# A graph layer and an attention layer in one kernel: norm 1's factor moved from the adjacency to the neighbour input, GpSimd's order around head 7, and the last batch's end in two parts

## The chip, the cores and the metric

The kernel runs on one core of a Trainium2 chip. The metric is the device time of one execution in microseconds, taken as the median of several runs. A core has five engines with an instruction queue each, which run side by side and meet only at semaphores: TensorE (PE, with its weight loads listed apart as PEld), VectorE (DVE), ScalarE (ACT), GpSimd (POOL) and SyncE (SP, which here only issues DMAs).

## What is computed

32 batches of a graph of 256 nodes with 256 features each. `adj` is a dense 256x256 matrix per batch. Cut to what matters:

```python
def gnn(x, adj, W):                       # first layer
    deg = sum(adj, axis=-1, keepdims=True)
    agg = adj @ x / maximum(deg, 1e-6)
    return relu(concat([x, agg], axis=2) @ W.T)

def attention(x, adj, ...):               # second layer, 8 heads of 32
    q, k, v = proj(Wq, bq), proj(Wk, bk), proj(Wv, bv)
    scores = (q @ k.T) * 32**-0.5 * (adj + adj)
    return (softmax(scores) @ v) @ Wo.T + bo

h = relu(layernorm(x))
x = x + gnn(h, adj, W)
h = relu(layernorm(x))
x = x + attention(h, adj, ...)
```

A layernorm is (x - mean) / sqrt(var + 1e-5). Below, its factor is 1/sqrt(var + 1e-5), one number per node.

## The kernel before, in words

**Number format.** The large products are exact to about 32 bits: each operand is kept as a high part in fp32r and a remainder (`_hi`, `_lo`), and a product is three matmuls (hi·hi, lo·hi, hi·lo). One 256x256x256 product is thus 12 matmuls of 128x128 by 256 columns. The high part is a copy that ScalarE makes; the remainder is a subtraction on VectorE.

**One batch.** It passes through these steps, with the tiles' names in the code:
- VectorE takes mean and variance of x (`first_statistics`), and GpSimd the factor of norm 1 (`first_factor`: `var1`, then `rstd1`, a [128, 2] tile that every batch writes anew). x comes transposed as well (`xt_sb`); VectorE takes the mean away (`centre`), and relu gives `h1t_hi` (ScalarE) and `h1t_lo` (VectorE). Since the factor is positive it comes behind relu and behind the product with the weights.
- PE multiplies `h1t` with the two halves of W: `self_product` and `neighbour_input`. The factor of norm 1 enters the self part in `self_copy` (ScalarE, two activations of 128x256 with `scale=rstd1`). On the neighbours' side the kernel before puts it into the adjacency: GpSimd multiplies the transposed adjacency in place with `rstd1` (`adjacency_scaled`) and splits it into `at_hi` and `at_lo` (`adjacency_split`), while the neighbour input itself is only split (`neighbour_input_hi`, one copy of 128x512 on ScalarE; `neighbour_input_lo`, one subtraction of 128x512 on VectorE). PE then multiplies adjacency and neighbour input (`neighbours`).
- VectorE adds the two parts (`first_layer_sum`), x (`residual`), and takes norm 2 (`second_statistics`, `second_norm` into `y2`); PE transposes it, ScalarE and VectorE split it (`h2t`).
- PE makes queries, keys and values. SP copies queries and keys to `kq_stack` by 12 DMAs of 128 KB. For each head: PE takes the scores; VectorE multiplies them with the mask and takes the row maxima (`masked_scores`, tiles `masked`, `row_max`); GpSimd multiplies the maxima with a constant (`negative_maxima`, tile `neg_max`); ScalarE takes the exponential with `neg_max` as bias (`exponentials`, tile `probs`); VectorE inverts the row sums; GpSimd multiplies `probs` by them (`normalised_attention`); PE transposes (`attn_transposed`), ScalarE copies the result out (`attn_copy`, tiles `attn_t_first` for heads 0 to 3 and `attn_t_last` for heads 4 to 7).
- PE multiplies with the values (`context`, into `ps_ctx`), ScalarE and VectorE split it (`ctxt_hi`, `ctxt_lo`), PE multiplies with Wo, VectorE adds x (`out_sb`), and SP stores.

**What sets the order.** Everything is written out by hand. Each engine runs `fill()` once and then `iteration(i)` for i = 0 to 34; an iteration has eight slots, g = 0 to 7. Iteration i holds the heads of batch i, the transposes, context and output of batch i-1, and the earlier steps of batches i+1 to i+4: norm 1 of i+4 (`first_statistics`, `first_factor`, `centre`, `first_norm_hi`), self and neighbour products of i+3, norm 2 and queries of i+2, keys and values of i+1. An engine never runs past an instruction that waits: what stands behind it in the queue waits too.

**The places of this case.** PE runs `self_product` at g = 0 into the PSUM tile `ps_front[0]`, `neighbour_input` and then `values` at g = 2, `context` and `neighbours` at g = 4. `values` writes `ps_front[0]` again, so it waits (`bank_read`) until `self_copy` on ScalarE has read it. ScalarE runs `self_copy` at g = 2, behind the exponentials of heads 0 and 1 and `keys_hi`. In iteration i a slot g of ScalarE takes the exponential of head g, while VectorE and GpSimd are a head further: `masked_scores(i, g+1)`, `negative_maxima(i, g+1)`. On GpSimd slot g = 6 begins with `adjacency_split`, and only then come head 7's maxima. 

The last batch (31) has no other work behind it: its transposes, context, split, product, sum and store follow each other in iteration 32, and the program ends when the store has landed. All batches' stores are issued one iteration after their sum.

Of the kernel before, what the change touches and what calls it, by code (L numbers as in the profile page):

```python
# [10 lines left out]
P = 128  # L11
N = 256
F = 256
T = N // P
# [69 lines left out]
def build(nc, x, xt, adjq, adjt, w0, wq, wk, wv, wo, bq, bk, bv, bo, out):  # L84
# [3 lines left out]
    with ExitStack() as ctx:  # L88
# [88 lines left out]
        s_out, s_added = sem("s_out"), sem("s_added")  # L177
        s_stats1, s_mv1, s_var1 = sem("s_stats1"), sem("s_mv1"), sem("s_var1")
# [3 lines left out]
        s_at_scaled = sem("s_at_scaled")  # L182
# [31 lines left out]
        def run(eng, iteration):  # L214
# [7 lines left out]
            for c in range(2 * last_pair + 2, B + BEHIND):  # L222
                iteration((0, c))

# [16 lines left out]
        def _(sp):  # L241
# [82 lines left out]
            def iteration(i):  # L324
                if there(i, 3):
                    load_adjq(shifted(i, 3))
                if there(i, -2):
# [16 lines left out]
            for p in range(2):  # L344
                sp.wait_ge(s_stored[p], 16 * (B // 2))

        @block.tensor
        def _(pe):
            mm = nc.tensor.matmul

            def product(dst, stationary, moving, first_s=0, first_m=0):

                for o in range(T):
                    for c in range(T):
                        for n, (a, b) in enumerate(PARTS):
                            last = mm(dst[:, o, :], stationary[a][:, first_s + c, o * P:o * P + P],  # L356
                                      moving[b][:, first_m + c, :],
                                      start=(c == 0 and n == 0), stop=(c == T - 1 and n == len(PARTS) - 1))
                return last

            def transposed(dst, src):

                for f in range(T):
                    for t in range(T):
                        last = nc.tensor.transpose(dst[:, f, t * P:t * P + P], src[:, t, f * P:f * P + P], ident[:, :])  # L365
                return last
# [9 lines left out]
            def direct_scores(g):  # L376
# [4 lines left out]
                for t in range(T):  # L381
                    for n, (k_part, q_part) in enumerate(STACK):
                        last = mm(ps_s[g % 2][:, t, :], kq[0][rows, q_part, 0, t * P:t * P + P], kq[0][rows, k_part, 0, :],
                                  start=(n == 0), stop=(n == len(STACK) - 1))
                return last

            def scores(i, g):
# [10 lines left out]
                for t in range(T):  # L398
                    last = mm(ps_s[g % 2][:, t, :], kq_stack[p][:, j, 1, ft, t * P:t * P + P],  # L399
                              kq_stack[p][:, j, 0, ft, :],  # L400
                              start=True, stop=True)
                last.then_inc(s_scores, 1)
# [11 lines left out]

            def context(i):

                for ft, attn_t in enumerate((attn_t_first[i[1] % 2], attn_t_last)):
                    for c in range(T):
                        for j in range(G):
                            h = G * ft + j  # L420
                            last = mm(ps_ctx[D * j:D * j + D, ft, :], v_sb[i[1] % 2][:, c, D * h:D * h + D],  # L421
                                      attn_t[:, j, c, :], start=(c == 0), stop=(c == T - 1))
                return last
# [92 lines left out]
            def first_means(m):  # L516
# [6 lines left out]
                for c in range(T):  # L523
                    last = mm(front_bank("mean", m)[:, 0, :], mean_of_rows[:, :], xt_sb[m[1] % 2][:, c, :],
                              start=(c == 0), stop=(c == T - 1))
                last.then_inc(s_row_mean, 1)

            def means(m):
# [3 lines left out]
                for t in range(T):  # L532
                    last = nc.tensor.transpose(front_bank("mean", m)[:, 0, t * P:t * P + P],
# [663 lines left out]
```

## Time and profile before

| | |
|---|---|
| median of 3 runs | 631.91 us (631.58 to 633.75) |
| profiled execution: its time | 631.41 us |
| its span, first to last instruction | 629.5 us |
| PE / PEld busy | 609.1 us (97%) / 560.0 us (89%) |
| DVE / ACT / POOL busy | 533.9 us (85%) / 542.9 us (86%) / 495.6 us (79%) |
| DMA engines busy | 62.0% of the span, 163 GB/s |
| mean granted TensorE clock | 0.997 |

The profiled execution's own time is 0.5 us below the median, and 1.9 us above its span. A busy share of PE counts pipelined matmuls whose ends are modelled, so that it can't tell small gaps from work; the rows of single matmuls are what shows those. A period of the steady state, from one iteration to the next, is 18.6 us.

### The profile page before, as it was taken

The page shows a single profiled execution, that of the slowest core. Times are in us where ns is not written, and L with a number is a line of the kernel's source. Part 1 is how long each engine was busy: PE and PEld are TensorE (multiplying, and loading weights), DVE is VectorE, ACT ScalarE, POOL GpSimd, SP SyncE. Part 2 cuts the span into 40 slices and gives each one's busy share as a digit, 9 for nine tenths or more (in the row PEclk, how much of TensorE's full clock was granted, in tenths as well). Part 3 has the DMA queues.
Part 4 walks back from the last instruction along what each step waited for, and adds up shares of the span by engine and source line. Part 5 has one row for each costly group of instructions (what it writes and reads, how often), then busy time and mean ns, then how long its engine had stood idle before and what let it go on. Part 6 is the DMA issues. An engine that isn't in the chain of part 4 may idle for free.

```text
span 629.5 us, 21514 instructions
## 1 busy us (share of the span) xinstructions
PE 609.1 (97%) x5526; PEld 560.0 (89%) x5526; DVE 533.9 (85%) x2116; ACT 542.9 (86%) x1651; POOL 495.6 (79%) x1065
## 2 busy tenths in 40 slices
PE   8998999999999999999999999999999999999985
PEld 8888999999999999999999999899999999998764
DVE  4888899898889888888988888989888898988762
ACT  4458889988888988888998888898888899889994
POOL 4669888888887878988788888787898888887682
PEclk9998999999999999999999999999999999999999
DMA  8466666656766666665765576665566676645550
GB/s 285 117 166 171 153 169 177 180 166 168 187 162 167 171 165 162 186 172 147 183 169 163 166 189 162 166 173 164 163 184 166 161 178 167 162 116 136 135 119 35
DMA packets 55607, 102.70 MB, mean 163 GB/s; under 512 B 9745, under 2 KB 9746, under 8 KB 55570
## 3 DMA queue, kind: packets, MB, share of 16 engines
q1 hardware_dynamic: 55570, 102.28, 62.0%
q8 instruction: 15, 0.25, 0.2%
q14 instruction: 22, 0.18, 0.1%
HBM read 35.13 MB, written 8.39 MB: 69 GB/s over the span
## 4 chain that ended last, share of the span: by engine, by line
PE 59%; ACT 17%; DVE 7%; issue 6%; POOL 3%; ACTq 0%; POOLq 0%; DVEq 0%
PE ps_front L356 29%; PE ps_t L365 12%; PE ps_ctx L421 9%; ACT probs L624 7%; PE ps_s L399 6%; ACT kq L660 3%; DVE masked L813 3%; ACT self_part L670 3%; PE ps_front L365 2%; ACT kq L652 2%; ACT attn_t_last L639 2%; DVE out_sb L1019 1%; POOL neg_max L1046 1%; POOL probs L1055 1%; DVE xt_sb L835 1%
## 5 line engine op out<-in xcount | busy, mean ns | idle before, releaser
L624 ACT ACTIVATE probs<-masked,neg_max 128x256 f32<-128x256 f32 x512 | 259.1, 519 | 47.8 <-POOL neg_max L1046 46.9
L1055 POOL TENSOR_SCALAR probs<-probs,inv_sum 128x256 f32<-128x256 f32 x512 | 240.7, 483 | 35.6 <-DVE inv_sum L823 35.3
L813 DVE CUSTOM_DVE_ANT_0 masked<-ps_s,mask 128x256 f32<-128x256 f32 x512 | 194.0, 417 | 8.2 <-PE ps_s L399 2.6
L365 PE MATMUL ps_t<-ident,probs 128*128 128x128 f32 x1024 | 136.5, 274 | 2.2 <-ACT attn_t_last L639 1.1
L365 PEld LDWEIGHTS ps_t<-ident,probs 128*128 128x128 f32 x1024 | 115.2, 141 | 6.1 <-POOL probs L1055 2.5
L399 PE MATMUL ps_s<-kq_stack 96*128 96x256 f32 x504 | 112.8, 305 | 1.8 <-DVE row_max L813 1.8
L624 ACT ACTIVATION_READ_ACCUMULATOR probs<-masked,neg_max 128x1 f32 x512 | 107.1, 209 | 0.0
L1046 POOL TENSOR_SCALAR neg_max<-row_max 128x2 f32<-128x2 f32 x256 | 65.3, 259 | 47.7 <-DVE row_max L813 31.8
L399 PEld LDWEIGHTS ps_s<-kq_stack 96*128 96x128 f32 x504 | 77.3, 191 | 3.7 <-DVE row_max L813 2.4
L639 ACT ACTIVATE attn_t_first<-ps_t 128x512 f32<-128x512 f32 x128 | 78.0, 609 | 1.7 <-PE ps_t L365 1.7
L639 ACT ACTIVATE attn_t_last<-ps_t 128x512 f32<-128x512 f32 x128 | 77.3, 605 | 0.9 <-PE ps_t L365 0.8
L356 PE MATMUL ps_front<-w_hi,h1t_hi 128*128 128x256 f32 x256 | 71.9, 281 | 0.0
L356 PE MATMUL ps_front<-w_lo,h1t_hi 128*128 128x256 f32 x256 | 71.4, 279 | 0.0
L356 PE MATMUL ps_front<-w_hi,h1t_lo 128*128 128x256 f32 x256 | 71.4, 279 | 0.0
L356 PE MATMUL ps_front<-h2t_hi,w_hi 128*128 128x256 f32 x248 | 69.8, 281 | 0.0
L356 PE MATMUL ps_front<-h2t_hi,w_lo 128*128 128x256 f32 x248 | 69.5, 280 | 0.0
L356 PE MATMUL ps_front<-h2t_lo,w_hi 128*128 128x256 f32 x248 | 69.3, 279 | 0.0
L823 DVE RECIPROCAL inv_sum<-row_sum 128x2 f32<-128x2 f32 x256 | 40.6, 159 | 27.5 <-ACT probs L624 23.0
L356 PEld LDWEIGHTS ps_front<-w_hi,h1t_hi 128*128 128x128 f32 x256 | 48.1, 188 | 0.2 <-DVE h1t_lo L828 0.2
L356 PEld LDWEIGHTS ps_front<-w_hi,h1t_lo 128*128 128x128 f32 x256 | 48.1, 188 | 0.0
L356 PEld LDWEIGHTS ps_front<-w_lo,h1t_hi 128*128 128x128 f32 x256 | 48.0, 188 | 0.0
L356 PEld LDWEIGHTS ps_front<-h2t_hi,w_hi 128*128 128x128 f32 x248 | 46.7, 188 | 0.1
(118 smaller groups left out, 1622.3 us busy)
## 6 DMA issues: line engine op xcount, KB each, us to landing
kq_stack<-kq SPq DMA_DIRECT2D x384, 128.0 KB, 2.4
xt_sb<-xt SPq DMA_DIRECT2D x32, 256.0 KB, 4.0
x_sb<-x SPq DMA_DIRECT2D x32, 256.0 KB, 3.2
adjt_sb<-adjt SPq DMA_DIRECT2D x32, 256.0 KB, 4.1
adjq_sb<-adjq SPq DMA_DIRECT2D x32, 256.0 KB, 2.7
mask<-adjq_sb SPq DMA_DIRECT2D x32, 256.0 KB, 2.3
out<-out_sb SPq DMA_DIRECT2D x32, 256.0 KB, 2.8
w_raw<-w SPq DMA_DIRECT2D x2, 256.0 KB, 3.8
```

The lines of the kernel that those rows point to most:

```text
L356: last = mm(dst[:, o, :], stationary[a][:, first_s + c, o * P:o * P + P], moving[b][:, first_m + c, :], start=(c == 0 and n == 0), stop=(c ...
L365: last = nc.tensor.transpose(dst[:, f, t * P:t * P + P], src[:, t, f * P:f * P + P], ident[:, :])
L399: last = mm(ps_s[g % 2][:, t, :], kq_stack[p][:, j, 1, ft, t * P:t * P + P], kq_stack[p][:, j, 0, ft, :], start=True, stop=True)
L421: last = mm(ps_ctx[D * j:D * j + D, ft, :], v_sb[i[1] % 2][:, c, D * h:D * h + D], attn_t[:, j, c, :], start=(c == 0), stop=(c == T - 1))
L624: last = nc.scalar.activation(probs[p][:, t, :], masked[p][:, t, :], ACT.Exp, bias=neg_max[:, p, t:t + 1], scale=SCALE2, accum_out=row_sum ...
L639: nc.scalar.activation(held[:, g % G, :, :], ps_t[g % 2][:, :, :], copy)\
L660: last = nc.scalar.activation(kq[m[1] % 2][:, K_HI, f, :], front_bank("k", m)[:, f, :], ACT.Identity, bias=bk_sb[:, f:f + 1])
L670: last = nc.scalar.activation(self_part[:, t, :], front_bank("self", m)[:, t, :], ACT.Identity, scale=rstd1[:, t:t + 1])
L813: last = v.tensor_tensor_reduce(out=masked[p][:, t, :], in0=ps_s[g % 2][:, t, :], in1=mask[m][:, t, :], scale=1.0, scalar=LOWEST, op0=ALU. ...
L823: v.reciprocal(inv_sum[:, p, :], row_sum[:, p, :]).then_inc(s_inv, 1)
L1046: gp.tensor_scalar(neg_max[:, p, :], row_max[:, p, :], -SCALE2, 0.0, ALU.mult, ALU.add)\
L1055: last = gp.tensor_scalar(probs[p][:, t, :], probs[p][:, t, :], inv_sum[:, p, t:t + 1], 0.0, ALU.mult, ALU.add)
```

## The change

Four edits, beside names (a helper variable `last` becomes `end` where it would hide a new function):

1. `adjacency_scaled` goes, and with it GpSimd's two multiplications of 128x256 per batch. The factor enters when the neighbour input is split: `neighbour_input_hi` becomes two activations of 128x256 with `scale=rstd1` and waits for `rstd1`, and `neighbour_input_lo` two scalar_tensor_tensor of 128x256 (multiply, subtract). `first_factor`, which overwrites `rstd1`, now also waits until the batch before has passed `neighbour_input_lo`.
2. On GpSimd `negative_maxima(i, g+1)` comes before `adjacency_split`. In the fill `residual_biased(0)` comes before `first_factor(3)`.
3. In VectorE's iteration 0, `neighbour_input_lo(3)` moves from g = 3 to g = 2, and the remainders of Wo's split from iteration 0 to iteration 1.
4. The last batch's context, split, product, sum and store are done in two parts, with semaphores of their own. PE takes the context of heads 0 to 3 between its transposes, and the half of the output product that needs only those before the context of heads 4 to 7; the sum and the store go by halves of the rows.

```diff
@@ sync
+                if last(shifted(i, -1)):
+                    m = shifted(i, -1)
+                    wait_count(sp, s_added, m, 1, 0)
+                    sp.dma_start(batch_of(out, shifted(m, -1)), out_sb[(B - 2) % 2][:, :, :])\
+                      .then_inc(s_stored[(B - 2) % 2], 16)
+                    for o in range(T):
+                        sp.wait_ge(s_last_added, o + 1)
+                        sp.dma_start(batch_of(out, m)[:, o, :], out_sb[m[1] % 2][:, o, :]).then_inc(s_last_stored, 16)
@@ tensor
+            def last_product_part(c, o):
+                dst = ps_front[o]
+                for n, (a, b) in enumerate(PARTS):
+                    end = mm(dst[:, o, :], ctxt[a][:, c, o * P:o * P + P], W[b][:, WO + c, :],
+                             start=(c == 0 and n == 0), stop=(c == T - 1 and n == len(PARTS) - 1))
+                return end
+            def last_first_half(m):
+                wait_count(pe, s_attn_copied, m, H, G)
...
+                context_half(m, 0, attn_t_first[m[1] % 2]).then_inc(s_last_ctx, 1)
+            def last_second_half(m):
+                pe.wait_ge(s_last_lo, 1)
+                wait_count(pe, s_added, m, 1, 0)
+                for o in range(T):
+                    last_product_part(0, o)
+                wait_count(pe, s_attn_copied, m, H, H)
+                context_half(m, 1, attn_t_last).then_inc(s_last_ctx, 1)
+                pe.wait_ge(s_last_lo, 2)
+                for o in range(T):
+                    last_product_part(1, o).then_inc(s_last_out, 1)
@@ scalar
+            def last_context_hi(ft):
+                act.wait_ge(s_last_ctx, ft + 1)
+                wait_count(act, s_out, number(B - 1), 1, 0)
+                nc.scalar.activation(ctxt[0][:, ft, :], ps_ctx[:, ft, :], copy).then_inc(s_last_hi, 1)
             def neighbour_input_hi(m):
...
-                nc.scalar.activation(nbr_in[0][:, :, :], front_bank("nbr_in", m)[:, :, :], copy)\
-                  .then_inc(s_nbr_in_hi, 1)
+                wait_count(act, s_rstd1, m, 1, 1)
+                for t in range(T):
+                    last = nc.scalar.activation(nbr_in[0][:, t, :], front_bank("nbr_in", m)[:, t, :], ACT.Identity,
+                                                scale=rstd1[:, t:t + 1])
+                last.then_inc(s_nbr_in_hi, 1)
@@ vector
+            def last_sum(m):
...
+                for o in range(T):
+                    dve.wait_ge(s_last_out, o + 1)
+                    v.tensor_tensor(out_sb[m[1] % 2][:, o, :], ps_front[o][:, o, :], x1_biased[m[1] % 2][:, o, :], ALU.add)\
+                     .then_inc(s_last_added, 1)
             def neighbour_input_lo(m):
                 wait_count(dve, s_nbr_in_hi, m, 1, 1)
-                v.tensor_tensor(nbr_in[1][:, :, :], front_bank("nbr_in", m)[:, :, :], f32(nbr_in[0][:, :, :]), ALU.subtract)\
-                 .then_inc(s_nbr_in_lo, 1)
+                for t in range(T):
+                    last = v.scalar_tensor_tensor(nbr_in[1][:, t, :], front_bank("nbr_in", m)[:, t, :], rstd1[:, t:t + 1],
+                                                  f32(nbr_in[0][:, t, :]), ALU.mult, ALU.subtract)
+                last.then_inc(s_nbr_in_lo, 1)
@@ gpsimd
             def first_factor(m):
                 wait_count(pool, s_mv1, m, 1, 1)
                 wait_count(pool, s_self_copied, m, 1, 0)
+                wait_count(pool, s_nbr_in_lo, m, 1, 0)
@@ gpsimd, iteration
                     if g == 4 and there(i, 4):
                         first_factor(shifted(i, 4))
+                    if head_there(i, g + 1):
+                        negative_maxima(i, g + 1)
                     if g == 6 and there(i, 4):
                         adjacency_split(shifted(i, 4))
-                    if head_there(i, g + 1):
-                        negative_maxima(i, g + 1)
                     if g in (0, 1, 3, 4, 5, 7) and head_there(i, g - 1):
                         normalised_attention(i, g - 1)
-                    if g == 4 and there(i, 4):
-                        adjacency_scaled(shifted(i, 4))
```

What the engines then execute shows the places. On GpSimd, in a late part of each iteration (`var`, `rstd` are norm 1's; `neg_max` are one head's maxima, `probs` one head's normalised attention by halves), before:

```order
L1075 TENSOR_SCALAR var<-mv 128x2
L1078 TENSOR_TENSOR rstd<-var,minus_half 128x2
L1046 TENSOR_SCALAR neg_max<-row_max 128x2
L1055 TENSOR_SCALAR probs<-probs,inv_sum 128x256 x2
L1087 TENSOR_SCALAR adjt_sb<-adjt_sb,rstd 128x256 x2
L1046 TENSOR_SCALAR neg_max<-row_max 128x2
L1055 TENSOR_SCALAR probs<-probs,inv_sum 128x256 x4
L1096 TENSOR_SCALAR at_hi<-adjt_sb 128x512
L1099 TENSOR_TENSOR at_lo<-adjt_sb,at_hi 128x512
L1046 TENSOR_SCALAR neg_max<-row_max 128x2 x2
L1055 TENSOR_SCALAR probs<-probs,inv_sum 128x256 x2
```

and the same stretch of the changed kernel:

```order
L1162 TENSOR_SCALAR var<-mv 128x2
L1165 TENSOR_TENSOR rstd<-var,minus_half 128x2
L1132 TENSOR_SCALAR neg_max<-row_max 128x2
L1141 TENSOR_SCALAR probs<-probs,inv_sum 128x256 x2
L1132 TENSOR_SCALAR neg_max<-row_max 128x2
L1141 TENSOR_SCALAR probs<-probs,inv_sum 128x256 x4
L1132 TENSOR_SCALAR neg_max<-row_max 128x2
L1173 TENSOR_SCALAR at_hi<-adjt_sb 128x512
L1176 TENSOR_TENSOR at_lo<-adjt_sb,at_hi 128x512
L1132 TENSOR_SCALAR neg_max<-row_max 128x2
L1141 TENSOR_SCALAR probs<-probs,inv_sum 128x256 x2
```

The pair that multiplied `adjt_sb` is gone, and of the two maxima that stood together behind `at_lo` (head 7's, and head 0's of the next batch) the first now stands ahead of `at_hi`.

On PE, the end of the program (iteration 32) before, with what an instruction waits for:

```order
L365 MATMUL ps_t<-ident,probs 128x128 [waits s_attn_copied,s_attn]
L365 MATMUL ps_t<-ident,probs 128x128 x3
L421 MATMUL ps_ctx<-attn_t_first,v_sb 32x256 [waits s_ctx_lo,s_v_copied,s_attn_copied]
L421 MATMUL ps_ctx<-attn_t_first,v_sb 32x256 x7
L421 MATMUL ps_ctx<-attn_t_last,v_sb 32x256 x8
L356 MATMUL ps_front<-w_hi,ctxt_hi 128x256 [waits s_added,s_ctx_lo]
```

and in the changed kernel (only the first of each six matmuls of a half product is shown):

```order
L435 MATMUL ps_ctx<-attn_t_first,v_sb 32x256 [waits s_ctx_lo,s_v_copied,s_attn_copied]
L435 MATMUL ps_ctx<-attn_t_first,v_sb 32x256 x7
L380 MATMUL ps_t<-ident,probs 128x128 [waits s_attn_copied,s_attn]
L380 MATMUL ps_t<-ident,probs 128x128 x3
L380 MATMUL ps_t<-ident,probs 128x128 [waits s_attn_copied,s_attn]
L380 MATMUL ps_t<-ident,probs 128x128 x3
L448 MATMUL ps_front<-w_hi,ctxt_hi 128x256 [waits s_added,s_last_lo]
...
L435 MATMUL ps_ctx<-attn_t_last,v_sb 32x256 [waits s_attn_copied]
L435 MATMUL ps_ctx<-attn_t_last,v_sb 32x256 x7
L448 MATMUL ps_front<-w_hi,ctxt_hi 128x256 [waits s_last_lo]
```

The first half of the context has moved ahead of the last two transposes, and half of the output product ahead of the second half of the context.

On VectorE, iteration 0, between the keys' remainder (`bk_sb`) and norm 2's result `y`, before:

```order
L858 SCALAR_TENSOR_TENSOR kq<-ps_front,bk_sb,kq 128x256
L850 SCALAR_TENSOR_TENSOR kq<-ps_ctx,bq_sb,kq 128x256 [waits s_q_hi]
L850 SCALAR_TENSOR_TENSOR kq<-ps_ctx,bq_sb,kq 128x256
L795 TENSOR_TENSOR w_lo<-w_raw,w_hi 128x512 [waits s_w_hi]
L813 ISA masked,row_max<-ps_s,mask 128x256 [waits s_scores,s_exp]
```

and in the changed kernel:

```order
L936 SCALAR_TENSOR_TENSOR kq<-ps_front,bk_sb,kq 128x256
L928 SCALAR_TENSOR_TENSOR kq<-ps_ctx,bq_sb,kq 128x256 [waits s_q_hi]
L928 SCALAR_TENSOR_TENSOR kq<-ps_ctx,bq_sb,kq 128x256
L979 SCALAR_TENSOR_TENSOR nbr_in_lo<-ps_front,rstd,nbr_in_hi 128x256 [waits s_nbr_in_hi]
L979 SCALAR_TENSOR_TENSOR nbr_in_lo<-ps_front,rstd,nbr_in_hi 128x256
L876 ISA masked,row_max<-ps_s,mask 128x256 [waits s_scores,s_exp]
```

The two halves of the neighbour input's remainder stand where the remainder of Wo stood; before, they came one head and the statistics later.

## Rows read from the trace of the kernel before

**Rows 1.** Windows: stretch, length, busy of PE, PEld, DVE, ACT, POOL; clock, DMA share, GB/s.
```profile
45.00:55.00 10.00, 8.40 (x56) 7.72 (x55) 8.70 (x39) 7.48 (x23) 8.25 (x19) 0.83 0.73 159
177.28:214.45 37.17, 36.83 (x345) 34.09 (x348) 33.10 (x133) 33.41 (x103) 30.74 (x67) 1.00 0.66 169
```

**Rows 2.** Timeline of PE, two iterations: start, duration, instruction, [idle before <- releaser].
```profile
99.12 0.28 PE L356 MATMUL ps_front<-w_hi,h1t_lo 128*128 128x256 f32 x1
99.52 0.36 PE L356 MATMUL ps_front<-w_hi,h2t_hi 128*128 128x256 f32 x1
...
266.25 0.28 PE L356 MATMUL ps_front<-w_hi,h1t_lo 128*128 128x256 f32 x1
266.71 0.36 PE L356 MATMUL ps_front<-w_hi,h2t_hi 128*128 128x256 f32 x1 [0.19 <-ACT self_part L670]
266.90 0.28 PE L356 MATMUL ps_front<-w_lo,h2t_hi 128*128 128x256 f32 x1
...
272.00 0.38 PE L356 MATMUL ps_front<-nbr_in_hi,at_hi 128*128 128x256 f32 x1
```

**Rows 3.** Timeline of ACT, the same two iterations.
```profile
98.53 0.85 ACT L670 ACTIVATE self_part<-ps_front,rstd 128x256 f32<-128x256 f32 x2
...
265.73 0.84 ACT L670 ACTIVATE self_part<-ps_front,rstd 128x256 f32<-128x256 f32 x2
...
276.89 0.64 ACT L693 ACTIVATE h1t_hi<-xt_sb 128x512 fp32r<-128x512 f32 x1 [0.39 <-DVE xt_sb L835]
278.99 0.51 ACT L624 ACTIVATE probs<-masked,neg_max 128x256 f32<-128x256 f32 x1 [1.47 <-POOL neg_max L1046]
```

**Rows 4.** Timeline of POOL, the later of these iterations.
```profile
271.07 0.23 POOL L1075 TENSOR_SCALAR var<-mv 128x2 f32<-128x2 f32 x1 [0.32 <-DVE mv L789]
...
274.42 1.85 POOL L1055 TENSOR_SCALAR probs<-probs,inv_sum 128x256 f32<-128x256 f32 x4
276.36 0.62 POOL L1096 TENSOR_SCALAR at_hi<-adjt_sb 128x512 fp32r<-128x512 f32 x1
...
278.44 0.67 POOL L1046 TENSOR_SCALAR neg_max<-row_max 128x2 f32<-128x2 f32 x2
```

**Rows 5.** Timeline of DVE, the same iteration.
```profile
270.72 0.66 DVE L900 TENSOR_TENSOR nbr_in_lo<-ps_front,nbr_in_hi 128x512 fp32r<-128x512 f32 x1
...
276.17 0.08 DVE L813 DVE_READ_ACCUMULATOR2_ANT row_max<- 128x1 f32 x1
```

**Rows 6.** Waits: who waits <- for whom: us in all, times, longest.
```profile
PE ps_front L356 <- ACT self_part L670: 3.0, 18, 0.2
```

**Rows 7.** Groups by form: instruction xcount | busy, mean ns | idle before, releasers.
```profile
L858 DVE SCALAR_TENSOR_TENSOR kq<-ps_front,bk_sb,kq 128x256 fp32r<-128x256 f32 x64 | 27.8, 475 | 0.0
...
L356 PEld LDWEIGHTS ps_front<-w_hi,h2t_hi 128*128 128x128 f32 x128 | 24.0, 188 | 9.3 <-issue 9.3
...
L678 ACT ACTIVATE nbr_in_hi<-ps_front 128x512 fp32r<-128x512 f32 x32 | 20.0, 624 | 2.7 <-PE ps_front L356 2.7
```

**Rows 8.** Timeline of PE, start of the program.
```profile
21.49 0.66 PE L365 MATMUL ps_t<-ident,y 128*128 128x128 f32 x4 [0.59 <-DVE y L800]
...
48.67 0.39 PE L356 MATMUL ps_front<-nbr_in_hi,at_hi 128*128 128x256 f32 x1 [1.07 <-DVE nbr_in_lo L900]
```

**Rows 9.** The chain that ended last, the last batch: start, us, what.
```profile
621.18 1.98 PE ps_ctx L421 x32
...
623.18 0.61 ACT ctxt_hi L760
...
623.81 0.70 DVE ctxt_lo L1005
...
624.55 1.72 PE ps_front L356 x12
...
626.29 0.69 DVE out_sb L1019
```

**Rows 10.** DMA issues: out<-in, queue, xcount, KB each, median us to landing.
```profile
kq_stack<-kq SPq DMA_DIRECT2D x384, 128.0 KB, 2.4
```

More of the change, by code:

```diff
@@ L223, in run, with last @@
                 iteration((0, c))
+        def last(m):
+            return isinstance(m[0], int) and m[1] == B - 1
         def number(c):
@@ L326, in iteration @@
                     load_adjq(shifted(i, 3))
-                if there(i, -2):
+                if last(shifted(i, -1)):
[6 more added lines that the diff above has]
+                        sp.dma_start(batch_of(out, m)[:, o, :], out_sb[m[1] % 2][:, o, :]).then_inc(s_last_stored, 16)
+                if there(i, -2) and not last(shifted(i, -2)) and not last(shifted(i, -1)):
                     m = shifted(i, -2)
@@ L586, in iteration @@
                         values(shifted(i, 1))
-                    if g == 4 and there(i, -1):
+                    if g == 0 and last(shifted(i, -1)):
+                        last_first_half(shifted(i, -1))
+                    if g == 4 and last(shifted(i, -1)):
+                        last_second_half(shifted(i, -1))
+                    if g == 4 and there(i, -1) and not last(shifted(i, -1)):
                         m = shifted(i, -1)
@@ L595, in iteration @@
                         neighbours(shifted(i, 3))
-                    if g == 6 and there(i, -1):
+                    if g == 6 and there(i, -1) and not last(shifted(i, -1)):
                         m = shifted(i, -1)
@@ L754, in iteration @@
                         self_copy(shifted(i, 3))
-                    if g == 6 and there(i, -1):
+                    if g == 2 and last(shifted(i, -1)):
+                        last_context_hi(0)
+                    if g == 4 and last(shifted(i, -1)):
+                        last_context_hi(1)
+                    if g == 6 and there(i, -1) and not last(shifted(i, -1)):
                         m = shifted(i, -1)
@@ L992, in iteration @@
                         first_statistics(shifted(i, 4))
-                    if g == 3 and there(i, 3):
+                    if g == 3 and there(i, 3) and not at_start(i, 0):
                         neighbour_input_lo(shifted(i, 3))
@@ L1000, in iteration @@
                         inverse_sums(i, 5)
-                    if g == 5 and there(i, -1):
+                    if g == 2 and last(shifted(i, -1)):
+                        last_context_lo(0)
+                    if g == 4 and last(shifted(i, -1)):
+                        last_context_lo(1)
+                        last_sum(shifted(i, -1))
+                    if g == 5 and there(i, -1) and not last(shifted(i, -1)):
                         m = shifted(i, -1)
@@ L1012, in iteration @@
                         inverse_sums(i, 6)
-                    if g == 7 and there(i, -1):
+                    if g == 7 and there(i, -1) and not last(shifted(i, -1)):
                         m = shifted(i, -1)
```

125 lines of the change are left out of this document (63 added, 62 removed).

## The prediction

> **What bounds the kernel now.** I first read the table of engines and the windows. Over two periods of the steady state PE is busy 36.83 of 37.17 us at the full clock, and every other engine has several us to spare [rows 1]. A time can therefore fall only where PE stands still for a moment, or outside the steady state. Whether there is such a moment a busy share can't say; the timeline of PE does, where the starts of neighbouring matmuls are compared. In a product they come 0.12 us apart. Ahead of `values` they don't: the last matmul of the neighbour input starts at 266.25, the first of `values` at 266.71 and the second at 266.90 [rows 2]. The first is 0.46 - 0.12 = 0.34 us late, the second another 0.07: 0.41 us lost in this round.
>
> Who holds it up stands in the same row: `self_part` on ACT, which runs from 265.73 to 266.57 [rows 3]. The first matmul starts 0.14 us after that end. So it does nine rounds earlier: 98.53 + 0.85 = 99.38 [rows 3], and 99.52 on PE, 0.40 behind the matmul before it [rows 2], a loss of 0.28 + 0.07 = 0.35. The pattern needs both `values` and `self_product` in the round, which iterations 1 to 28 have.
>
> Why is `self_part` late? I followed ACT's queue back. It is gapless from `self_part` to the first exponential of a head 7, which in the next round waits 1.47 us for `neg_max` [rows 3]. VectorE had head 7's `row_max` ready at 276.25 [rows 5]. But GpSimd's queue then went through the two split operations of the adjacency from 276.36, and took that maximum at 278.44 only [rows 4]. So there is a chain: GpSimd's order delays ACT, ACT's delay reaches `self_part`, and that stops PE for 0.4 us.
>
> **The change part by part.**
>
> *Head 7's maxima first.* Their input is there at 276.25, and GpSimd's queue is free of the attention's products at 276.27 [rows 4, 5]. ACT is done with `h1t_hi` 1.47 us before 278.99 and can take head 7 then [rows 3]. PE needs 0.41 of those 1.47. The adjacency split behind it comes later by one `neg_max`, about 0.2 us, and loses the two multiplications ahead of it (four of their kind take 1.85 [rows 4], a pair 0.93), so head 0's maxima, which follow it, are not later than before.
>
> *The factor at the copies.* GpSimd saves the 0.93 us, which is off the path. ACT pays for it: two activations of 128x256 with a scale take 0.84 us [rows 3] where one of 128x512 took 0.62 [rows 7]: 0.22 per batch. VectorE takes two scalar_tensor_tensor: the nearest row has 0.475 each, 0.95 together at most [rows 7], against 0.66 [rows 5]: at most 0.29. I cost both at nothing. ACT's 0.22 lies in the 1.47 us just won, and in its idle 0.39 + 1.47 per round [rows 3]; without that cover it would delay `self_part` of the next round by 0.22, and `values` with it. VectorE's 0.29 has a margin of its own: `nbr_in_lo` ends at 271.38 and `neighbours` starts at 272.00 [rows 2, 5], 0.62 us. But PE will arrive there 0.41 us earlier. If VectorE came no earlier, 0.62 - 0.41 - 0.29 would be -0.08, so a new stall of 0.1 us would begin. VectorE waits for the exponentials (it reuses `masked` after four heads), so it does come earlier with ACT; I take no stall.
>
> *The new wait in `first_factor`.* Norm 1's `var` starts at 271.07 [rows 4]. It must now wait for `nbr_in_lo`, which with its added 0.29 ends at 271.67: 0.6 us later. Behind it on GpSimd stand `rstd` and head 5's maxima, and ACT waits for those. It makes up for it two entries later, where the pair of 0.93 us is gone, and ACT's idle time of 1.86 us covers the rest.
>
> *Sum for the steady state.* 28 rounds by 0.40 (of the 0.35 and 0.41 read, nearer the later one, since most rounds are later) are 11.2 us. The weight loads of `values` give a bound from below: 9.3 us idle ahead of them [rows 7]; 28 by 0.41, 11.5, is the one from above.
>
> By the waits, PE lost only 3.0 us to `self_part`, in 18 places [rows 6], since a matmul's modelled end covers most of each gap. The Trainium skill, Perfetto Trace Analysis, section Identifying the Most-Contended Engine, says that TensorE's matmul busy share is a poor measure, pipelined as matmuls are, and that the share of weight loads is a better one. By busy time and waits the term would be 3.0 us, by the weight loads 9.3. This trace sides with the weight loads: the starts give 11.2.
>
> *Start of the program.* Iteration 0's `neighbours(3)` waits 1.07 us for `nbr_in_lo` [rows 8]. With the new order VectorE makes that remainder one head and the statistics earlier, where it made Wo's, so the wait goes. A pair of at most 0.95 [rows 7] stands there for a subtraction of 128x512 like that of 0.66 [rows 5], and norm 2's `y` behind it comes some 0.2 later, on which PE would then wait. Net 0.9, bounds 0 and 1.07. Batch 0's `y` makes PE wait 0.59 [rows 8]; GpSimd's queue ahead of it loses multiplications, but the splits put some 0.5 us into the chain before: I take 0.3, bounds 0 and 0.59. Then, from 45 to 55 us, the granted clock averages 0.83 [rows 1]; between its two levels of 1.2 and 2.4 GHz that is 1.7 us lost in 10. The wait of 1.07 us lies in this stretch. Whether the clock still drops without it no row shows: 0 or 1.7, and I take 0.7. Together 1.9 us, bounds 0 and 3.4. Wo's remainder has its own slot in iteration 1, before the first output product needs it.
>
> *End.* Before, the context takes 1.98 from 621.18, its copy 0.61, its remainder 0.70, the product 1.72, the sum 0.69, to 626.98; the store lands with the span's end at 629.5, 2.5 us later [rows 9]. Now behind the last transpose stands half a context, taken as 1.05 from 621.2 (half of 1.98, and a little for the last matmul's way out): 622.3. Half a copy at 0.42 [rows 3] ends by 622.72, half a remainder at 0.475 [rows 7] by 623.22, the product's six matmuls by 624.2 (1.72 less six starts of 0.12), the second sum, at 0.42 to 0.475, by 624.8 (the first half's sum runs under it from 623.9). That is 2.2 us before 626.98, and a store of 128 KB takes 2.4 [rows 10] for 2.5: 2.3 us in all. From below: if the second store began only when the first had landed, 624.35 + 2.4 + 2.4 = 629.15, a gain of 0.35. But the 384 DMAs of this size would need 922 us one after another [rows 10], more than the whole span, so SP's DMAs overlap, and I take 2.3; 2.6 with shorter sums.
>
> The Trainium skill, DMA: Bandwidth & Descriptors, section Anatomy of one DMA, speaks against two stores: about 2.0 us of each are fixed, so small ones should be joined. An estimate from its figures is 2.3 us for each half, and 4.6 if the fixed parts don't overlap; by that the end would gain 0.5, and the sum would be 1.8 us less. The trace has them overlap, as the sentence on the 384 DMAs says.
>
> *In all:* 11.2 + 1.9 + 2.3 = 15.4 us. The profiled execution took 631.4; that gives 616.0, and as the median lies 0.5 above it, **616.5 us**.
>
> **The rivals.**
>
> *The stall moves (0.10).* PE, 0.4 us earlier, finds `nbr_in_lo` not ready, and stands before `neighbours` for 0.2 us per round: half of the 11.2 is given back, **622**. For it speaks that the margin after both shifts is about nothing; against it, that VectorE's waits shrink too.
>
> *The stall at `values` stays (0.07).* If ACT takes its time from something that I don't see in its queue, or PE has no more to give than the 3.0 us of its wait row, 11.2 falls to between 0 and 3.0: **625 to 628**. Against it speaks the constant 0.14 us between `self_part` and `values`. This is also the case that the change doesn't do what it says.
>
> *Slower: the loop through `rstd1` (0.06).* The new wait closes a ring: `nbr_in_lo`, `first_factor`, head 5's maxima, ACT's exponential, VectorE's next heads, and the next `nbr_in_lo`. Counted in full, the added 0.6, 0.29 and 0.22 make 1.1 us against ACT's idle 1.86. If the ring needs more than a round, PE waits at `neighbours`, once per round: with s us each the time is 616.5 + 28 s. At s = 0.41 the steady state's gain is gone, above 0.66 the kernel is slower by over 0.5% (635.1). With 0.8, about one head's pair on VectorE, it is **639**.
>
> **How the numbers follow.** The forecast has 0.77, the rivals 0.10, 0.07 and 0.06. A measurement of this kernel can tell about 0.5%, 3.2 us: faster means below 628.7. The forecast and the first rival are there, half of the second is counted so: 0.77 + 0.10 + 0.035 = 0.905, rounded to 0.90 for what no row shows; slower is the third with 0.06, the same 0.04. The forecast's own range: all bounds at their best give 11.5 + 3.4 + 2.6 = 17.5, so 614.4; all at their worst 9.3 + 0 + 0.35 = 9.65, so 622.3. For the range I go to 612 below, since an ACT that is 1 us ahead may also end short waits that the rows put down to nobody, and to 623 above, which takes in the first rival.
>
> **What would show it.** Right: the period falls from 18.6 to about 18.2; the first matmul of `values` starts 0.12 us behind its forerunner; ACT's wait of 1.47 for `neg_max` ahead of head 7 is mostly gone, GpSimd's `neg_max` stands at the end of head 7's `row_max`; no row of the pair on `adjt_sb`; `self_part` ends well before the neighbour input does; no wait of 1.07 at 48; the chain's end has two short sums. Wrong: a gap on PE ahead of `neighbours` with `nbr_in_lo` as its releaser (first or third rival, by its size), `self_part` still 0.14 us ahead of `values` (second), a store that begins when the other has landed (the end's lower bound), or a clock that drops elsewhere.

## The result and the profile after

The changed kernel takes **628.22 us** (median of 5 runs, 626.82 to 629.64) against 631.72 before (5 runs): a ratio of 0.994, 95% interval 0.9916 to 0.9963. It is faster by 3.5 us, 0.55%, where I forecast 15.4.

The windows after, with the columns of [rows 1]:

```profile
45.00:55.00 10.00, 8.16 (x67) 7.47 (x66) 9.33 (x39) 7.31 (x24) 6.91 (x17) 1.00 0.51 114
177.28:214.45 37.17, 36.81 (x344) 34.20 (x344) 34.16 (x135) 34.06 (x105) 29.53 (x63) 1.00 0.67 169
```

The clock no longer dips near 50 us. But in the steady state PE is busy 36.81 of 37.17 us, as before (36.83). From the starts of 24 consecutive contexts the period is 18.50 us, and was 18.60.

The timeline of PE around `values` after (columns as in [rows 2]), and ahead of it the wait that PE has now:

```profile
267.05 0.66 PE L380 MATMUL ps_t<-ident,probs 128*128 128x128 f32 x4 [0.15 <-POOL probs L1141]
...
269.08 0.28 PE L371 MATMUL ps_front<-w_hi,h1t_lo 128*128 128x256 f32 x1
269.20 0.28 PE L371 MATMUL ps_front<-w_hi,h2t_hi 128*128 128x256 f32 x1
269.32 0.28 PE L371 MATMUL ps_front<-w_lo,h2t_hi 128*128 128x256 f32 x1
```

The stall of [rows 2] is gone: 0.12 us from start to start. In its place PE waits before it transposes head 7's attention, 2 us earlier in the round. The waits over the whole of the changed kernel (columns as in [rows 6]):

```profile
ACT probs L674 <- POOL neg_max L1132: 38.0, 60, 2.2
...
POOL var L1162 <- DVE nbr_in_lo L979: 27.2, 27, 1.0
...
PEld ps_t L380 <- POOL probs L1141: 14.2, 31, 1.1
```

The second row is new: GpSimd waits 27.2 us for `nbr_in_lo`, the wait that the change adds to `first_factor`, 1.0 us in each round. The third has grown. Before, it was:

```profile
PEld ps_t L365 <- POOL probs L1055: 2.5, 5, 0.7
```

The weight loads now wait 14.2 us for GpSimd's `probs`. That is 11.7 us more, and more than the 9.3 us that `values` gave back [rows 7].

By the two traces, 1.6 us apart in span: up to batch 0's context the changed kernel is 2.35 us later (68.30 for 65.95), from there to batch 30's context it gains 1.69, and behind that 2.26. The profiled execution is the longest of its five; the start differs from run to run.

### The profile page after: what moved, and what is told of

It reads as the page before. It is cut to its first block, busy times and chain, and to the rows that moved or that the text cites. A ratio compares the mean times of both kernels' runs of the same rounds, so it can differ in the third digit from the quotient of the medians.

```text
span 627.9 us, 21505 instructions
## 1 busy us (share of the span) xinstructions
PE 606.4 (97%) x5526; PEld 558.4 (89%) x5526; DVE 551.6 (88%) x2150; ACT 550.8 (88%) x1684; POOL 469.7 (75%) x1001
## 4 chain that ended last, share of the span: by engine, by line
PE 52%; POOL 15%; issue 14%; DVE 13%; ACT 4%; POOLq 1%; DVEq 1%; SPq 0%; ACTq 0%
PE ps_front L371 22%; PE ps_t L380 11%; PE ps_ctx L435 8%; POOL probs L1141 8%; PE ps_s L414 5%; DVE masked L876 5%; POOL neg_max L1132 3%; ACT probs L674 3%; POOL x_biased L1185 2%; PE ps_front L380 2%; DVE out_sb L1105 1%; DVE xt_sb L898 1%; POOL at_hi L1173 1%; PE ps_t L428 1%; PE ps_front L579 1%
## 5 line engine op out<-in xcount | busy, mean ns | idle before, releaser
L1141 POOL TENSOR_SCALAR probs<-probs,inv_sum 128x256 f32<-128x256 f32 x512 | 253.6, 508 | 29.0 <-DVE inv_sum L886 28.7
L380 PE MATMUL ps_t<-ident,probs 128*128 128x128 f32 x1024 | 140.2, 274 | 7.4 <-POOL probs L1141 6.6
L380 PEld LDWEIGHTS ps_t<-ident,probs 128*128 128x128 f32 x1024 | 114.8, 141 | 15.5 <-POOL probs L1141 14.2
L674 ACT ACTIVATION_READ_ACCUMULATOR probs<-masked,neg_max 128x1 f32 x512 | 104.4, 204 | 0.0
L1132 POOL TENSOR_SCALAR neg_max<-row_max 128x2 f32<-128x2 f32 x256 | 59.7, 233 | 57.8 <-DVE row_max L876 44.9
```

The costliest lines, as they stand in the source:

```text
L380: end = nc.tensor.transpose(dst[:, f, t * P:t * P + P], src[:, t, f * P:f * P + P], ident[:, :])
L674: end = nc.scalar.activation(probs[p][:, t, :], masked[p][:, t, :], ACT.Exp, bias=neg_max[:, p, t:t + 1], scale=SCALE2, accum_out=row_sum[ ...
L1132: gp.tensor_scalar(neg_max[:, p, :], row_max[:, p, :], -SCALE2, 0.0, ALU.mult, ALU.add)\
L1141: end = gp.tensor_scalar(probs[p][:, t, :], probs[p][:, t, :], inv_sum[:, p, t:t + 1], 0.0, ALU.mult, ALU.add)
```

## Experiments

Every time is a median of 4 to 12 runs, with the ratio to the kernel before on the same chip.

### First round: which edit takes the gain back

Theory A took GpSimd's run from head 7's row maxima to head 7's normalised attention for the new bound; theory B, the new wait.

**Split first.** The changed kernel, but:
```diff
+                    if g == 6 and there(i, 4):
+                        adjacency_split(shifted(i, 4))
                     if head_there(i, g + 1):
                         negative_maxima(i, g + 1)
-                    if g == 6 and there(i, 4):
-                        adjacency_split(shifted(i, 4))
```


> The changed kernel with one edit undone: on GpSimd the adjacency split stands ahead of head 7's maxima again. Theory A (the round is now bound by GpSimd's run of work from head 7's row maxima to head 7's normalised attention, which PE's transposes wait for): GpSimd has 1.1 us idle ahead of head 7's maxima, the split falls into it, head 7's attention is ready about 1.5 us earlier, PE's waits for it (14.2 us of weight loads) go, the period falls from 18.50 to about 18.15, and the time to about 618 (616 to 621). Theory B (the new wait of norm 1's factor for the neighbour input's remainder, 27.2 us in all, holds GpSimd and through it PE): that wait stays, and head 7's maxima come up to 0.8 us later, so 628 to 631.

618.13 us, ratio 0.9793 (0.9772 to 0.9815), period 18.10. As A had it.

**Two factors.** `rstd1` in two buffers by the batch's parity:
```diff
-                wait_count(pool, s_self_copied, m, 1, 0)
-                wait_count(pool, s_nbr_in_lo, m, 1, 0)
+                wait_count(pool, s_self_copied, m, 1, -1)
+                wait_count(pool, s_nbr_in_lo, m, 1, -1)
```


> The changed kernel with two buffers for norm 1's factor, so that it waits for the neighbour input's remainder of two batches before, which is long done. Theory A: GpSimd only waits later, at head 7's maxima, for VectorE; the period stays at 18.5 and the time within 1 us of 628.2. Theory B: the 27.2 us of waiting go, the period falls to about 18.15, 618.

615.84 us, ratio 0.9766 (0.9743 to 0.9789), period 18.04. A failed by 12 us; B had the cause, and gave 618.

**Whole end.** The changed kernel with `last(m)` always false: the end in one part.

> The changed kernel with the last batch's end in one part, as before. Both theories: the two-part end is worth 2.3 us (15.64 us from the start of batch 30's context to the end in the trace after, 17.9 before), so 630.5, with 629.5 to 631.5.

630.23 us, ratio 0.9992 (0.9976 to 1.0007): 2.0 us above the changed kernel, in the range. By the two ratios, each to its own runs of the kernel before, it is 3.3 us.

**Order only.** The kernel before with `negative_maxima` ahead of `adjacency_split`, the diff's hunk in `iteration` without its last two lines.

> The kernel before with one edit alone: head 7's maxima ahead of the adjacency split on GpSimd. The factor is still multiplied into the adjacency, and there is no new wait. Theory A: the split starts 0.3 us later, and head 7's attention, for which PE's transposes are just in time before, comes 0.3 us later too, so PE waits there instead of ahead of the values: within 2 us of 631.7, rather above than below. Theory B: without the new wait the stall of 0.4 us per round ahead of the values simply goes, so about 620.5.

618.66 us, ratio 0.9806 (0.9783 to 0.9828), period 18.09. A failed again. One edit of two lines gives 12 us on its own; the change as a whole gave 3.5.

So neither theory holds alone: taking away the wait helps, and so does leaving the wait and taking the split out from behind head 7's maxima. Both must lie on one path. I followed it in the timelines after, from one remainder of the neighbour input (`nbr_in_lo`) to the next. The rows of the three engines are to be read together, by their starts. VectorE:

```profile
272.52 0.84 DVE L979 SCALAR_TENSOR_TENSOR nbr_in_lo<-ps_front,rstd,nbr_in_hi 128x256 fp32r<-128x256 f32 x2
...
276.00 0.17 DVE L886 RECIPROCAL inv_sum<-row_sum 128x2 f32<-128x2 f32 x1 [0.54 <-ACT probs L674]
276.49 0.69 DVE L1091 TENSOR_TENSOR ctxt_lo<-ps_ctx,ctxt_hi 128x512 fp32r<-128x512 f32 x1 [0.32 <-ACT ctxt_hi L823]
277.09 0.87 DVE L995 SCALAR_TENSOR_TENSOR l_sum<-ps_front,deg_inv,self_part 128x256 f32<-128x256 f32 x2
...
278.56 0.08 DVE L876 DVE_READ_ACCUMULATOR2_ANT row_max<- 128x1 f32 x1
...
280.51 1.15 DVE L891 SCALAR_TENSOR_TENSOR h1t_lo<-xt_sb,h1t_hi 128x512 fp32r<-128x512 f32 x1
...
283.81 0.08 DVE L876 DVE_READ_ACCUMULATOR2_ANT row_max<- 128x1 f32 x1
284.02 0.69 DVE L944 SCALAR_TENSOR_TENSOR x<-l_sum,x_sb 128x512 f32<-128x512 f32 x1
...
290.97 0.84 DVE L979 SCALAR_TENSOR_TENSOR nbr_in_lo<-ps_front,rstd,nbr_in_hi 128x256 fp32r<-128x256 f32 x2
```

GpSimd:

```profile
273.55 0.22 POOL L1162 TENSOR_SCALAR var<-mv 128x2 f32<-128x2 f32 x1 [0.99 <-DVE nbr_in_lo L979]
273.86 0.70 POOL L1165 TENSOR_TENSOR rstd<-var,minus_half 128x2 f32<-128x2 f32 x1
274.65 0.19 POOL L1132 TENSOR_SCALAR neg_max<-row_max 128x2 f32<-128x2 f32 x1
...
278.84 0.19 POOL L1132 TENSOR_SCALAR neg_max<-row_max 128x2 f32<-128x2 f32 x1 [1.10 <-DVE row_max L876]
279.12 0.62 POOL L1173 TENSOR_SCALAR at_hi<-adjt_sb 128x512 fp32r<-128x512 f32 x1
279.82 1.29 POOL L1176 TENSOR_TENSOR at_lo<-adjt_sb,at_hi 128x512 fp32r<-128x512 f32 x1
...
282.61 1.30 POOL L1185 TENSOR_TENSOR x_biased<-x,out_bias 128x512 f32<-128x512 f32 x1
```

ScalarE, head 5's exponential, and the copy of the context behind it:

```profile
274.87 0.51 ACT L674 ACTIVATE probs<-masked,neg_max 128x256 f32<-128x256 f32 x1 [0.58 <-POOL neg_max L1132]
...
275.88 0.58 ACT L823 ACTIVATE ctxt_hi<-ps_ctx 128x512 fp32r<-128x512 f32 x1
```

In this order of starts each row begins soon after the one before it ends: DVE's remainder, POOL's factor and head 5's maxima, ACT's exponential and `ctxt_hi`, DVE's `ctxt_lo`, `l_sum` and head 7's row maxima, POOL's head 7, split and `x_biased`, DVE's `residual` (the tile `x`). The last row is the first again, 18.45 us later. That is a ring, and its length is the period. (VectorE's inverse waits for head 5's exponential too, but `ctxt_lo` behind it waits 0.32 us more, for `ctxt_hi`.) VectorE's `residual` waits for `x_biased` at 283.9 (it overwrites the `x1` that GpSimd reads), and from there VectorE works without a longer pause to the remainder. PE isn't on the ring. By the weight loads it waits 14.2 us in 31 waits, 0.46 each, about what 18.50 lies above the 18.02 to 18.10 that other kernels reach. I call this theory R.

Between head 7's row maxima and `residual` the ring has two branches of almost the same length. GpSimd's, through the split and `x_biased`, ends last, but by little: VectorE's own queue stands still for only 0.13 us ahead of `residual` (283.89 to 284.02).

### Second round: the ring

**Order and wait.** Order only, and one line in `first_factor` that this kernel doesn't need:
```diff
                 wait_count(pool, s_self_copied, m, 1, 0)
+                wait_count(pool, s_nbr_in_lo, m, 1, 0)
```


> The kernel before with head 7's maxima first (618.66 us by itself) and, alone of the other edits, the new wait of norm 1's factor for the neighbour input's remainder, which this kernel doesn't need. Theory R (a ring of waits through four engines bounds the round: remainder, factor, head 5's maxima, exponential and inverse, VectorE's sums ahead of head 7, head 7's row maxima, GpSimd's split and the output bias behind them, VectorE's queue to the next remainder): the wait alone closes the ring, whose one segment is 0.18 us shorter here (0.66 for 0.84 of the remainder), so the period is 18.3 to 18.4 and the time 624 to 628. Rival W (what takes the gain back is the longer work of the two copies and remainders on ScalarE and VectorE): it stays at 618.7.

624.03 us, ratio 0.9892 (0.9877 to 0.9907): 5.4 us lost by a wait alone. Its period is 18.31; the ring gave 18.50 - 0.18 = 18.32. Rival W is out as the reason. But once the ring is closed, the longer remainder does cost its 0.18 us in every round.

**Clear start.** Two factors, and in the fill:
```diff
                 first_factor(number(1))
+                wait_count(pool, s_x1, number(0), 1, 1)
                 adjacency_split(number(1))
```


> The changed kernel with two buffers for the factor (615.84 us), and in the fill GpSimd takes the second batch's split only when VectorE has made the first batch's residual. Theory C (in the start, splits that come earlier than before run beside VectorE's operations on two operands in SBUF, which take 1.7 us there for 0.7 before): the residual takes 0.7, the wait of 1.04 us on PE at 20 us goes, 1.0 us less: 614.8. Rival: the residual is long for another reason, or the split's delay costs as much: 615.8 or more. In the loop nothing changes under either.

616.36 us, ratio 0.9775 (0.9761 to 0.9788). Half of C: the residual takes 0.69 us again, and PE's wait at 20 us falls from 1.04 to 0.34, but the second split is later, the factor of norm 2 behind it too, and PE waits 0.60 for `y` instead. No gain.

**Two factors, split first.** Both edits of the first round.

> Two buffers for the factor, with the split ahead of head 7's maxima as in the kernel before: the move of the factor without the change of order and without the wait. Theory R: the ring is open, and the split lies in GpSimd's idle time that the two multiplications left, so PE bounds the round all the same: period 18.0 to 18.1, 615.8 to 617.5. Rival O (only the order of the maxima frees PE): the stall ahead of the values is back, 18.4 or more, 626 or more.

615.78 us, ratio 0.9759 (0.9745 to 0.9772), period 18.02. Rival O is out: with the factor moved and no wait, the order of the maxima is worth nothing.

**Order, start and end.** The changed kernel without its first edit (the factor goes into the adjacency, as before, with no new wait).

> The changed kernel without its first edit: the factor is multiplied into the adjacency as before, while head 7's maxima first, VectorE's new order in the start and the two-part end stay. Theory R: 618.66 us less 2.3 for the end and 0.9 for the start, 615.5 (614.5 to 616.5). Rival: the first edit is needed for a part of the gain, then above 618.

617.45 us, ratio 0.979 (0.9777 to 0.9804). The end's 2.0 us hardly show in the medians (1.2 below order only, with runs 2.4 us apart), and nothing shows of the start's 0.9: 0.95 us above the expected range. In the two traces the end shows whole: from batch 30's context to the end of the span it is 15.55 us here and 17.97 in order only.

### Third round: is it a ring, and what is the start worth

**Old start.** Two factors and split first, with VectorE's order in iteration 0 as before the change.

> Two buffers for the factor and the split ahead of the maxima (615.78 us), with VectorE's order in iteration 0 as in the kernel before. Reading of the traces: what the new order saves at 48 us, PE waits later for head attention at 60 us (2.19 us there for 1.65), so it is worth nothing: 615.8 within 0.7. As I predicted it: worth 0.9, so 616.7.

615.27 us, ratio 0.9758 (0.9745 to 0.9771): the third edit is worth nothing. This is the lowest median of all, 2.1% below the changed kernel; the 0.5 us that it lies below the kernel with both edits (615.78) are within the spread of the runs.

**Longer.** The changed kernel with two needless operations at one place of the ring:
```diff
                         first_factor(shifted(i, 4))
+                        for n in range(2):
+                            gp.tensor_scalar(spare[n][:, :], minus_half[:, :], 1.0, 0.0, ALU.mult, ALU.add)
```


> The changed kernel with two needless GpSimd operations on 128x2 (0.17 us each) between norm 1's factor and head 5's maxima. Theory R (the ring bounds the round and has no slack): every us put into it lengthens the period by as much, 28 rounds by 0.34 us, 9.5 us more: about 637.5 (635 to 639). Rival P (PE bounds the round, GpSimd has time to spare): 628.2, or 1 us more.

641.62 us, ratio 1.0154 (1.013 to 1.0178), 13.4 us more than without. GpSimd's timeline in this kernel shows why it is above the expected 639:

```profile
258.81 0.70 POOL L1166 TENSOR_TENSOR rstd<-var,minus_half 128x2 f32<-128x2 f32 x1
259.60 0.34 POOL L1215 TENSOR_SCALAR spare<-minus_half 128x2 f32<-128x2 f32 x2
260.01 0.19 POOL L1133 TENSOR_SCALAR neg_max<-row_max 128x2 f32<-128x2 f32 x1
```

The pair puts 0.41 us into the path (260.01 for 259.60), not 0.34. The period is 18.89; the ring gives 18.50 + 0.41 = 18.91. Rival P is out. 28 rounds by 0.39 are 11 us. The other 2 lie at the end, where the granted clock fell in this execution (columns as in [rows 1]):

```profile
614.00:618.00 4.00, 3.03 (x24) 2.83 (x24) 3.59 (x19) 4.00 (x16) 2.74 (x7) 1.00 0.91 213
618.00:622.00 4.00, 3.11 (x18) 2.76 (x19) 2.27 (x14) 4.00 (x16) 3.61 (x11) 0.78 0.06 23
622.00:626.00 4.00, 4.00 (x32) 2.46 (x34) 1.62 (x11) 3.42 (x13) 2.93 (x9) 0.50 0.01 2
```

0.50 is the lower of the clock's two levels, 1.2 GHz, and PE had been busy for 3.03 of the 4 us before it began to fall. From batch 28's context to the end of the span this execution takes 45.27 us, and the changed kernel, whose clock is 1.00 up to 626 us, 43.17. The two executions of this kernel with a mean clock of 1.000 took 637.87 and 639.66 us.

**Longer, with two factors.**

> The same two operations in the kernel with two buffers for the factor (615.84 us). Theory R: the ring is open and the place is off the path, so 615.8 within 1 us. If it rises by 5 us or more, the place bounds the round without the wait as well, and the ring isn't the reason.

619.84 us, ratio 0.9832 (0.9819 to 0.9846), 4 us more than without: a miss by 3. The ring isn't open then, only shorter. `first_factor` needs `mv1`, which VectorE makes right ahead of the remainder, so without the wait it still starts 0.31 us behind the start of the remainder (1.03 us in the changed kernel). And head 5's maxima need VectorE's row maxima, which come behind the remainder. The rows of two factors show that wait:

```profile
265.76 0.84 DVE L979 SCALAR_TENSOR_TENSOR nbr_in_lo<-ps_front,rstd,nbr_in_hi 128x256 fp32r<-128x256 f32 x2
266.38 0.70 POOL L1165 TENSOR_TENSOR rstd<-var,minus_half 128x2 f32<-128x2 f32 x1
267.49 0.19 POOL L1132 TENSOR_SCALAR neg_max<-row_max 128x2 f32<-128x2 f32 x1 [0.42 <-DVE inv_sum L886]
```

(The row names the inverse, which VectorE runs right behind the row maxima; the code waits for the row maxima.) Head 5's maxima start 1.73 us behind the remainder here, and 2.13 in the changed kernel's rows above. This place tells how long the ring is. What follows it, up to the next remainder, is 18.50 - 2.18 = 16.32 us in the changed kernel, and with it the other periods come out (places are means of 14 or 15 rounds, from the starts in the timelines):

| kernel | head 5's maxima behind the remainder's start | ring worked out | period measured |
|---|---|---|---|
| changed | 2.18 | | 18.50 |
| order and wait | 1.99 | 18.31 | 18.31 |
| longer | 2.58 | 18.90 | 18.89 |
| two factors | 1.73 | 18.05 | 18.04 |
| two factors, longer | 1.81 | 18.13 | 18.14 |
| order only | 1.54 | 17.86 | 18.09 |

So with two factors the ring has next to no slack. It is as long as PE's own round, if that is the 18.02 of the kernel "two factors, split first", where VectorE waits 27 times for PE's scores (12.6 us in all). In order only the ring is 0.2 us shorter than the round.

In the kernel "split first" the place is 2.18 too, with a period of 18.10: the wait still closes the ring, which is 0.40 shorter behind head 5's maxima. GpSimd's branch ended last by only 0.13 us, so that is not all of it. VectorE's own queue got shorter as well, since `h1t_lo`, which stands in it, no longer runs beside `at_lo`. In the changed kernel, and in "split first" (columns as in [rows 7]):

```profile
L891 DVE SCALAR_TENSOR_TENSOR h1t_lo<-xt_sb,h1t_hi 128x512 fp32r<-128x512 f32 x32 | 36.8, 1150 | 0.0
L891 DVE SCALAR_TENSOR_TENSOR h1t_lo<-xt_sb,h1t_hi 128x512 fp32r<-128x512 f32 x32 | 25.8, 806 | 0.1
```

No run takes the two apart.

## Why the prediction was wrong

**The stall and its cause: right.** GpSimd's order delayed ACT, ACT delayed `self_part`, and that stopped PE. Order only shows it by itself: 12 us by one edit, for 11.2 in the sum. By the period it is 0.51 us a round (18.60 to 18.09) for the 0.40 read, so the gap ahead of `values` was not all; what the rest was, no run shows. The weight loads' 9.3 us told the size better than the 3.0 of the waits.

**The step that failed: "ACT's idle time of 1.86 us covers the rest".** I found the new wait, worked out that it makes head 5's maxima 0.6 us late, and set that against an idle time that ACT has behind heads 6 and 7. The delay meets ACT at head 5, where it is not idle, and goes from there to VectorE: `ctxt_hi` stands behind that exponential, and VectorE's `ctxt_lo` waits for it, ahead of `l_sum` and head 7's scores. So head 7's row maxima come late. Behind them the change had put the split, which before ran in the time up to them; GpSimd now idles 1.10 us there and does the split afterwards, beside VectorE's `h1t_lo`. Each of the two alone is covered or nearly so (order only 18.09, split first 18.10). Together they close a ring of 18.50 us, 0.4 to 0.5 above PE's own round. In numbers: head 5's maxima stand 2.18 us behind the start of the remainder, and 1.54 before the change. The wait is 0.45 of these 0.64 us and the longer remainder 0.19; I had costed both at nothing.

**The rival that happened, with the wrong sign and chance.** The third rival names this ring and gives 616.5 + 28 s, with the gain of the steady state gone at s = 0.41. Measured, s is 18.50 - 18.10 = 0.4, which gives 627.7, and the time is 628.2. I had priced it only as a loss, from s = 0.66, at 0.06, since I had summed the delays against one engine's idle time and had not walked the ring once around.

**`neighbours`: wrong place.** I looked for a new stall at `nbr_in_lo` before `neighbours`. There is none in the steady state; PE waits for head 7's attention.

**The start: 1.9 us forecast, none seen.** The wait of 1.07 us did go, but the third edit is worth nothing (old start), as PE waits later for GpSimd's attention (2.19 us at 60.46 in order, start and end). The wait of 0.59 us for batch 0's `y` went too, but at 21.91 PE waits 1.04 us for `nbr_in_lo` instead. And the clock stayed up, but the edit was not needed for that. The same stretch in order only, which has VectorE's old order and still the wait of 1.07 us, and in old start:

```profile
45.00:55.00 10.00, 8.38 (x67) 7.51 (x67) 9.67 (x41) 8.65 (x28) 8.23 (x20) 1.00 0.73 162
45.00:55.00 10.00, 7.94 (x56) 7.50 (x55) 8.99 (x37) 6.74 (x20) 6.68 (x17) 0.83 0.60 130
```

From batch 0's `neighbours` to its context PE takes 52.11 us before, where the clock fell, and 51.70 in order only, where it did not: 0.4 us, where I had reckoned with 0 or 1.7.

The first and the third edit together cost in the start. That stretch takes 52.79 us in the changed kernel, and 52.75 to 53.31 in all eight traces with both edits. With the first alone it is, in one trace each, 52.22 (old start), with the third alone 52.13 (order, start and end), with neither 51.70 to 52.11 in three traces. A row of DVE's timeline that changed is the first batch's residual, before:

```profile
16.55 0.69 DVE L866 SCALAR_TENSOR_TENSOR x<-l_sum,x_sb 128x512 f32<-128x512 f32 x1
```

and after:

```profile
18.18 1.72 DVE L944 SCALAR_TENSOR_TENSOR x<-l_sum,x_sb 128x512 f32<-128x512 f32 x1
```

The second one runs beside GpSimd's `at_lo` (18.07, 1.29 us long). But this row doesn't account for the loss: old start has 1.73 us there, too, and clear start, with 0.69, still takes 52.85 for the stretch. Of the 2.35 us, 1.67 lie ahead of batch 0's `neighbours`, which starts between 13.79 and 15.51 us in the traces of these kernels. How much of that is chance, as the first loads land at other times from run to run, stays open.

**The end: right.** 2.26 us by the traces, 2.0 to 3.3 by the whole end, for 2.3. The chain that ended last, after, for the last batch (start, us, what):

```profile
622.01 1.04 PE ps_ctx L435 x16
...
623.08 0.39 ACT ctxt_hi L696
...
623.50 0.43 DVE ctxt_lo L912
...
623.98 0.63 PE ps_front L448 x3
...
624.73 0.42 DVE out_sb L921
```

Counted from batch 30's context, the second half context starts 9.75 us behind it, for 9.6 in the forecast, since PE does the first half product before it. The two halves of the store overlap, and each lands 1.8 us after its issue, as the row of the DMA issues shows (columns as in [rows 10]):

```profile
out<-out_sb SPq DMA_DIRECT2D x2, 128.0 KB, 1.8
```

From the end of the last sum (the two halves run from 624.73 to 625.49) to the end of the span it is 2.4 us, as forecast. So the fixed parts of the two stores do not add up here. In the section that the prediction names, the Trainium skill gives its 2.0 us for DMAs that GpSimd issues; SP issues these.

What stays open: why the round is 18.09 in order only, where the ring is shorter, and 18.02 in "two factors, split first".

## What to carry to other kernels

An added wait is not priced by the idle time of the engine that waits, but by the ring that it closes: follow what it releases through every queue until the same instruction comes again, and compare that length with the period. Two edits that each fit into slack can use the same slack, so take the sum along each ring, not per edit. When a scratch tile gets a second reader, a second buffer costs 8 bytes a partition here, and was worth 12 us.

## What was not expected of the hardware

VectorE's `h1t_lo`, which reads two operands from SBUF, takes 777 ns on average before, 1150 in the changed kernel and 797 in "two factors, split first": it is long where it runs beside GpSimd's `at_lo`, which also reads two. In the start of the changed kernel the row is 9.09 with 1.76 us, while `at_lo` runs from 8.72 to 10.31: it ends 0.54 us behind `at_lo`. So does the residual above (19.90 for 19.36), and `h1t_lo` in the ring's rows ends 0.55 us behind (281.66 for 281.11), whenever they started. The Trainium skill, SBUF — State Buffer, section Who interferes with whom, says that VectorE and GpSimd share a pair of ports, that the lock on it is exclusive, and that a VectorE instruction with two inputs in SBUF contends with a GpSimd instruction that reads SBUF; the trace agrees.

With two factors it hardly cost time: `h1t_lo` still takes 1112 ns there, with the split first as well 797, and the two kernels take 615.84 and 615.78 us. In the changed kernel, where the wait closes the ring, it stands in the ring's longest stretch of VectorE's queue.
